# Third and fourth attention of an eight-layer network: one cast and one subtraction per half, a reciprocal in two pieces, the scaling on GpSimd, and another order of the small jobs

## The chip, the cores and the metric

The kernel runs on one core of one Trainium2 chip. The metric is the device time of one execution in microseconds (us). Before the change it is 3304.0 us, the median of three runs (3297.48, 3304.0, 3304.73).

## The reference

The network has four layers, each an attention and a feed-forward part, with a layer norm after each, on 2 x 1024 tokens of 128 channels in fp32. The change lies in the attentions of the last two layers, which one function computes:

```python
# third: 8 heads of 64, one key and value head shared by all; fourth: 16 heads of 64
q = x @ Wq * 64 ** -0.5;  k = x @ Wk;  v = x @ Wv
attn = softmax(q @ k.T, axis=-1)          # 1024 x 1024 per sequence and head
out  = concat_heads(attn @ v) @ Wo
```

## The kernel before, in words

The stage `deep_attention_stage` (L867) runs twice, with 8 and with 16 heads. A job is one head of one sequence: 16 jobs in the third attention, 32 in the fourth. A job has 8 steps, one for each block of 128 rows. Each engine has its own program over all steps, and semaphores tie them together.

**Two passes over the scores.** In pass one (`max_slot`, L1015) PE multiplies a block of 128 queries with all 1024 keys in the fast fp32r format, from values rounded to it ("highs"), into a slot of two PSUM banks. VectorE takes the negated maximum of each row (L1236). Pass two (`score_slot`, L1029) runs LAG = 11 steps later: it computes the scores transposed, keys on the partitions, with four matmuls. The first two are high times high. The other two (L1042) add the cross terms with the "lows" (the exact value minus its high) and the row of maxima. ScalarE takes the exponential (L1173) into one of P_RING = 4 buffers. There are RING = 3 slots, which both passes use in turn: the pass-one slot of a step waits for the exponential two steps back, the pass-two slot for the maximum one step back.

**What happens to the exponentials.** PE multiplies them with the values (`value_products`, L1046, two blocks at every second step; fp32, four passes). GpSimd adds up the eight blocks of a job (L1002, 7 additions). PE sums the result over the partitions with a matrix of ones (`sums`, L1062). VectorE takes the reciprocal (L1206) and multiplies the saved output `out_raw` by it in two halves (L1213, both inputs in SBUF). For each pair of jobs PE applies the output projection in two halves (`project_out`, L1095), and VectorE adds it to `acc_cols` (L1225).

**Operands.** `project` (L1077) gives 64 rows of queries and 64 rows of keys for half of the positions. ScalarE rounds them in two instructions (L1142, L1143), and VectorE takes the lows in two (L1188, L1190). SyncE's queue copies the high halves to where the matmuls need them (`repeat_highs`, L965, two DMAs of 256 KB a job) and the row of maxima (`rows_of`, L972).

**The work bank.** One PSUM bank, `work`, serves the sums, the transposition of the maxima (`turn_max`, L1071), both projections of the operands, the values (`project_values`, L1085) and the output projection. `take_work` (L1008) makes each use wait until the reader of the one before is done. Where a use stands in the step is written out by hand:

```python
    ROWS_AT, SPLIT_AT, VALUES_AT, OUT_AT = 1, (3, 4), (5, 6), (0, 2)
    SAVE_AT, SUMS_AT = 2, 4
```

With LAG = 11, SUMS_AT = 4 falls into step 7 of a job. PE issues sums, then scores, and goes on to the next step. VectorE runs its maximum, then the reciprocal and both multiplications, and only then the maximum of the next step.

Of the kernel before, what the change touches and what calls it, by code (L numbers as in the profile page):

```python
# [35 lines left out]
P = 128  # L36
BATCH = 2
SEQ = 1024
# [828 lines left out]
def deep_attention_stage(nc, per, name, n_heads, v_heads, scale, w_q, w_k, w_v, w_o, plus_x):  # L867
# [17 lines left out]
    with Stage(nc, name) as st:  # L885
# [4 lines left out]
        queries = [st.sb(f"queries{k}", [P, SEQ], F32R) for k in range(BUFS)]  # L890
        keys = [st.sb(f"keys{k}", [P, SEQ], F32R) for k in range(BUFS)]
        queries_b = [st.sb(f"queries_b{k}", [P, SEQ], F32R) for k in range(BUFS)]
# [7 lines left out]
        recip = st.sb("recip", [P, HALF])  # L900
# [8 lines left out]
        keys_in, queries_in, rows_in = st.sem("keys_in"), st.sem("queries_in"), st.sem("rows_in")  # L909
# [32 lines left out]
        def value_tiles(step):  # L942

            n, i = divmod(step, QB)
            g, at = divmod(n, GROUP)
            if n == 0:
                return {0: [0], 1: [1], 2: [2], 5: [3], 6: [4], 7: [5]}.get(i, [])
            if n == 1:
                return {5: [6], 6: [7]}.get(i, [])
            if (g + 1) * GROUP >= JOBS or i not in VALUES_AT:  # L950
                return []
            first, second = {2: (0, 1), 3: (2, None), 4: (3, 4), 5: (5, None), 6: (6, None),
                             7: (7, None)}.get(at, (None, None))
            t = (first, second)[VALUES_AT.index(i)]
            return [] if t is None else [(g + 1) * QB + t]

        @block.sync
        def _(sp):
# [6 lines left out]
            def repeat_highs(n):  # L965

                k = n % BUFS
                sp.wait_ge(rounded, 4 * (n + 1))
                sp.dma_start(keys[k][low, :].bitcast(F32), keys[k][high, :].bitcast(F32)).then_inc(keys_in, 16)
                sp.dma_start(queries_b[k][high, :].bitcast(F32), queries[k][low, :].bitcast(F32)).then_inc(queries_in, 16)  # L970

            def rows_of(n):  # L972

                sp.wait_ge(rows_copied, n + 1)
                sp.dma_start(queries_b[n % BUFS][0:1, :].bitcast(F32), max_rows[n % 2][:, :]).then_inc(rows_in, 16)

            repeat_highs(0)
            sp.wait_ge(rows_set, 3 * BUFS)
            for n in range(JOBS):
                if n + 1 < JOBS:  # L980
                    repeat_highs(n + 1)
# [1608 lines left out]
```

## Time and profile before

| | |
|---|---|
| median of three runs | 3304.0 us |
| profiled execution, device time | 3306.5 us |
| its span | 3304.9 us |
| mean granted clock of TensorE | 0.856 |
| busy: PE, VectorE, ScalarE, GpSimd | 75%, 56%, 36%, 33% of the span |
| third attention, first to last row of maxima | 1262.5 to 1731.0 us |
| fourth attention, the same | 2049.3 to 3049.0 us |

Times are from the start of the span. The busy shares are means over twenty stages of different kinds, so they bound nothing by themselves. The timeline's lines merge neighbouring instructions of a kind: start, length, engine, line, operation, output and inputs, count, and in brackets how long the engine stood idle before and who ended it. Matmuls are pipelined, so the distance of two starts is the cost of a matmul and not its length. An fp32 matmul has two records. Clock 1.00 in a window is 2.4 GHz.

### The profile page before, as it was taken

The numbers are of one execution on the slowest core, as the hardware profiler recorded it, in microseconds if no ns is written. First come the engines' busy times: TensorE is split into PE (matmuls) and PEld (weight loads), VectorE is DVE, ScalarE is ACT, GpSimd is POOL, SyncE is SP. The second block draws the span as 40 slices with busy tenths as digits, with TensorE's granted clock in tenths as the row PEclk, the third lists the DMA queues.
The fourth block names the chain that finished last, engine by engine and source line by source line (L and its number), as shares of the span: only waits on it lengthen the run. The fifth ranks groups of instructions, "written<-read, shape, count | busy, mean of one in ns | idle before, by whom it ended". The sixth has DMA issues, their size and how long they took to land. (4 is left out here: it accounts for less than half of the span.)

```text
span 3304.9 us, 36780 instructions
## 1 busy us (share of the span) xinstructions
PE 2475.9 (75%) x12877; PEld 1413.1 (43%) x12877; DVE 1850.6 (56%) x2504; ACT 1181.1 (36%) x1924; POOL 1102.0 (33%) x676
## 2 busy tenths in 40 slices
PE   4788876599955717877874895887788878787597
PEld 2333334466644604433432782443343434343344
DVE  6888843555532236666664554666656666665311
ACT  1566651466711203333321222333333333333221
POOL 2000000444422233555553001555545454555200
PEclk7999995666767958989986896999989989999798
DMA  2011103100013711000000002000000000000100
GB/s 49 13 20 16 16 3 100 50 26 26 19 51 106 212 25 26 20 14 20 20 7 2 25 15 45 13 20 13 19 14 20 17 16 13 20 20 7 37 0 13
DMA packets 84452, 96.37 MB, mean 29 GB/s; under 512 B 21019, under 2 KB 66148, under 8 KB 84308
## 3 DMA queue, kind: packets, MB, share of 16 engines
q1 hardware_dynamic: 71108, 78.07, 9.2%
q0 software_dynamic: 3888, 8.86, 0.9%
q10 hardware_dynamic: 9312, 7.54, 0.8%
q8 instruction: 88, 1.44, 0.2%
q14 instruction: 56, 0.46, 0.0%
HBM read 45.46 MB, written 16.78 MB: 19 GB/s over the span
## 5 line engine op out<-in xcount | busy, mean ns | idle before, releaser
L1002 POOL TENSOR_TENSOR L_attn_prob_sum<-L_attn_prob_sum,L_attn_probs 128x1024 f32<-128x1024 f32 x288 | 693.5, 2408 | 552.7 <-ACT L_attn_probs L1173 533.8
L1173 ACT ACTIVATE L_attn_probs<-L_attn_slots 128x1024 f32<-128x1024 f32 x384 | 392.6, 1025 | 912.6 <-PE L_attn_slots L1042 885.6
L1236 DVE TENSOR_REDUCE L_attn_neg_max<-L_attn_slots 128x1 fp32r<-128x1024 f32 x384 | 466.8, 1222 | 112.6 <-PE L_attn_slots L1025 106.8
L1057 PE MATMUL L_attn_outs<-L_attn_probs,L_attn_values 128*64 128x512 f32 x1536 | 396.1, 639 | 1.9 <-ACT L_attn_out_raw L1156 1.5
L1025 PE MATMUL L_attn_slots<-L_attn_keys,L_attn_queries 128*128 128x512 f32 x768 | 351.2, 543 | 9.5 <-DMA L_attn_keys<-L_attn_keys 9.1
L1039 PE MATMUL L_attn_slots<-L_attn_queries,L_attn_keys 128*128 128x512 f32 x768 | 278.0, 445 | 100.3 <-DVE L_attn_neg_max L1236 94.4
L811 DVE TENSOR_REDUCE L_attn_part_max<-L_attn_slots 128x2 f32<-128x1024 f32 x256 | 311.4, 1223 | 71.3 <-PE L_attn_slots L616 69.0
L765 ACT ACTIVATE L_attn_probs<-L_attn_slots 128x1024 f32<-128x1024 f32 x256 | 247.6, 1026 | 163.6 <-PE L_attn_slots L616 163.6
L1039 PEld LDWEIGHTS L_attn_slots<-L_attn_queries,L_attn_keys 128*128 128x128 f32 x768 | 136.6, 201 | 289.9 <-issue 136.9
L1042 PE MATMUL L_attn_slots<-L_attn_queries_b,L_attn_keys_b 128*128 128x512 f32 x768 | 255.3, 415 | 0.0
L205 POOL MEMSET L_norm_power<- 128x16 f32 x8 | 0.9, 113 | 750.4 <-POOLq L80 747.3
L1206 DVE RECIPROCAL L_attn_recip<-L_attn_work 128x512 f32<-128x512 f32 x48 | 161.1, 3357 | 101.4 <-PE L_attn_work L1067 101.4
L1188 DVE TENSOR_TENSOR L_attn_queries<-L_attn_work,L_attn_queries 64x512 fp32r<-64x512 f32 x96 | 65.7, 684 | 268.6 <-ACT L_attn_keys L1143 268.6
L1025 PEld LDWEIGHTS L_attn_slots<-L_attn_keys,L_attn_queries 128*128 128x128 f32 x768 | 157.0, 216 | 134.3 <-issue 111.8
L1213 DVE TENSOR_TENSOR L_attn_out_pair<-L_attn_out_raw,L_attn_recip 64x512 f32<-64x512 f32 x96 | 207.4, 2160 | 3.2
L1002 POOL TENSOR_TENSOR L_attn_prob_sum<-L_attn_probs 128x1024 f32<-128x1024 f32 x48 | 113.3, 2360 | 228.5 <-ACT L_attn_probs L1173 228.5
L616 PE MATMUL L_attn_slots<-L_heads_keys,L_heads_queries 64*128 64x512 f32 x512 | 122.7, 477 | 88.1 <-ACT L_attn_probs L765 65.2
L1057 PEld LDWEIGHTS L_attn_outs<-L_attn_probs,L_attn_values 128*64 128x64 f32 x1536 | 98.9, 144 | 204.7 <-issue 184.1
L1081 PE MATMUL L_attn_work<-x_cols,L_attn_w_qk 128*128 128x512 f32 x192 | 110.4, 658 | 91.1 <-DVE L_attn_keys_b L1190 70.2
L1099 PE MATMUL L_attn_work<-L_attn_out_pair,L_attn_w_out 128*128 128x512 f32 x96 | 75.7, 882 | 134.4 <-DVE L_attn_out_pair L1213 132.9
L1042 PEld LDWEIGHTS L_attn_slots<-L_attn_queries_b,L_attn_keys_b 128*128 128x128 f32 x768 | 153.6, 200 | 37.0
L1487 ACT ACTIVATE L_attn_probs<-L_attn_masked,L_attn_neg_max 128x272 f32<-128x272 f32 x256 | 129.8, 511 | 32.9 <-DVE L_attn_neg_max L1559 32.9
(298 smaller groups left out, 3869.7 us busy)
## 6 DMA issues: line engine op xcount, KB each, us to landing
L_attn_keys<-L_attn_keys SPq DMA_DIRECT2D x48, 256.0 KB, 3.1
L_attn_queries_b<-L_attn_queries SPq DMA_DIRECT2D x48, 256.0 KB, 3.7
L_experts_up<-L_ffn_routed_gate_w SPq DMA_DIRECT2D x48, 128.0 KB
L_experts_up<-L_ffn_routed_up_w SPq DMA_DIRECT2D x48, 128.0 KB
L_experts_down<-L_ffn_routed_down_w SPq DMA_DIRECT2D x48, 128.0 KB
L_attn_keys<-L_stack_k SPq DMA_DIRECT2D x32, 128.0 KB
L_attn_queries<-L_stack_q SPq DMA_DIRECT2D x32, 128.0 KB
L_sorted_x<-L_router_zeros SPq DMA_DIRECT2D x1, 3072.0 KB
```

What stands on the lines that cost most here:

```text
L765: nc.scalar.activation(probs[:, v % P_RING, :, h * HALF:(h + 1) * HALF], slots[:, score_place(s) % RING, :, :], ACT.Exp, scale=scale).then ...
L811: nc.vector.tensor_reduce(part_max[n % 2][:, i, :], slots[:, max_place(step) % RING, :, :], AX.X, ALU.max).then_inc(maxed, 1)
L1002: nc.gpsimd.tensor_tensor(prob_sum[n % 2][:, :], first, probs[:, s % P_RING, :], ALU.add).then_inc(summed, 1)
L1025: last = nc.tensor.matmul(slots[:, max_place(m) % RING, c, :], queries[k][:, j * P:(j + 1) * P], keys[k][:, half(c)], start=True, stop=True)
L1039: nc.tensor.matmul(at[:, c, :], keys[k][:, j * P:(j + 1) * P], queries[k][:, half(c)], start=True, stop=False)
L1042: last = nc.tensor.matmul(at[:, c, :], keys_b[k][:, j * P:(j + 1) * P], queries_b[k][:, half(c)], start=False, stop=True)
L1057: last = nc.tensor.matmul(outs[c * D:(c + 1) * D, :], values[g % 2][:, j, at:at + D], probs[:, v % P_RING, half(c)], start=j == 0, stop=j ...
L1173: nc.scalar.activation(probs[:, s % P_RING, :], slots[:, score_place(s) % RING, :, :], ACT.Exp, scale=scale).then_inc(exp_done, 1)
L1206: nc.vector.reciprocal(recip[:, :], work[:, :]).then_inc(recip_done, 1)
L1213: nc.vector.tensor_tensor(out_pair[p % 2][e * D:(e + 1) * D, half(c)], out_raw[m % 2][part, :], recip[part, :], ALU.mult).then_inc(scaled, 1)
L1236: nc.vector.tensor_reduce(neg_max[n % 2][:, i:i + 1], slots[:, max_place(step) % RING, :, :], AX.XY, ALU.max, negate=True).then_inc(maxed, 1)
L1487: last = nc.scalar.activation(probs[r][:, j, :], masked[k][:, j, :], ACT.Exp, scale=scale, bias=neg_max[k][:, j:j + 1], accum_out=sums[k][ ...
```

## The change

In the same stage:

- The rows of queries and keys stay together in one tile `highs`, and their lows in one tile `lows`, so a half needs one rounding on ScalarE and one subtraction on VectorE, each over 128 rows. The operand tiles that the matmuls need besides are filled by DMAs: four of 256 KB a job and one row, in place of two. The first `max_slot` of a job waits for the copies of the keys and the row, and for no lows; the first `score_slot` waits for the lows.
- The reciprocal is taken in two pieces of 256 columns: the first after the maximum of the step, the second after the maximum of the next step. Its result has two buffers.
- The two multiplications go to GpSimd, after its fourth addition of the next job, with waits on its own semaphores before and behind them.
- The uses of the work bank get a step and a place in it (0: after `max_slot`, 1: after the value products, 2: after `score_slot`). BUFS goes from 3 to 4, P_RING from 4 to 5, and there are 13 more empty steps at the end.

```diff
-    BUFS, RING, P_RING = 3, 3, 4
+    BUFS, RING, P_RING = 4, 3, 5
-    ROWS_AT, SPLIT_AT, VALUES_AT, OUT_AT = 1, (3, 4), (5, 6), (0, 2)
-    SAVE_AT, SUMS_AT = 2, 4
-    LAST = N + LAG + QB
+    ROWS_AT, SPLIT_AT, VALUES_AT = (0, 0), ((1, 1), (3, 1)), (7, 2)
+    SUMS_AT, OUT_AT, SCALE_AT = (5, 1), ((7, 1), (0, 2)), 4
+    LAST = N + 4 * QB
...
         def _(sp):
-            def repeat_highs(n):
+            def place_parts(n):
                 k = n % BUFS
-                sp.wait_ge(rounded, 4 * (n + 1))
-                sp.dma_start(keys[k][low, :].bitcast(F32), keys[k][high, :].bitcast(F32)).then_inc(keys_in, 16)
-                sp.dma_start(queries_b[k][high, :].bitcast(F32), queries[k][low, :].bitcast(F32)).then_inc(queries_in, 16)
+                sp.wait_ge(rounded, 2 * (n + 1))
+                for tile in (keys, keys_b):
+                    sp.dma_start(tile[k][low, :].bitcast(F32), highs[k][high, :].bitcast(F32)).then_inc(keys_in, 16)
+                sp.wait_ge(lows_done, 2 * (n + 1))
+                sp.dma_start(keys_b[k][high, :].bitcast(F32), lows[k][high, :].bitcast(F32)).then_inc(lows_in, 16)
+                sp.wait_ge(keys_in, 16 * (3 * n + 2))
+                sp.dma_start(highs[k][D:D + 1, :].bitcast(F32), keys[k][D + 1:D + 2, :].bitcast(F32)).then_inc(keys_in, 16)
+                sp.wait_ge(lows_in, 16 * (2 * n + 1))
+                sp.dma_start(lows[k][high, :].bitcast(F32), highs[k][low, :].bitcast(F32)).then_inc(lows_in, 16)
...
         def _(pool):
+            def scale_out(m, after):
+                p, e = divmod(m, 2)
+                pool.wait_ge(recip_done, 2 * (m + 1))
+                pool.wait_ge(saved, m + 1)
+                pool.wait_ge(summed, after)
+                if p >= 2:
+                    pool.wait_ge(out_done, 2 * (p - 1))
+                for c in range(2):
+                    if m or c:
+                        pool.wait_ge(scaled, 2 * m + c)
+                    part = slice(c * D, (c + 1) * D)
+                    nc.gpsimd.tensor_tensor(out_pair[p % 2][e * D:(e + 1) * D, half(c)], out_raw[m % 2][part, :],
+                                            recip[m % 2][part, :], ALU.mult).then_inc(scaled, 1)
...
+                if i == SCALE_AT and n:
+                    scale_out(n - 1, (QB - 1) * n + i)
+            scale_out(JOBS - 1, (QB - 1) * JOBS)
...
             for step in range(LAST):
                 s = step - LAG
                 if step < N:
                     max_slot(step)
+                between(step, 0)
+                for v in (s - 4, s - 3) if s % 2 == 0 else ():
+                    if 0 <= v < N:
+                        value_products(v)
+                between(step, 1)
                 if 0 <= s < N:
                     score_slot(s)
+                between(step, 2)
...
-                nc.scalar.activation(queries[k][low, half(c)], work[low, :], ACT.Copy).then_inc(rounded, 1)
-                nc.scalar.activation(keys[k][high, half(c)], work[high, :], ACT.Copy).then_inc(rounded, 1)
+                nc.scalar.activation(highs[n % BUFS][:, half(c)], work[:, :], ACT.Copy).then_inc(rounded, 1)
...
+                nc.vector.tensor_tensor(lows[k][:, half(c)], work[:, :], highs[k][:, half(c)].bitcast(F32),
                                         ALU.subtract).then_inc(lows_done, 1)
...
+            def invert(m, c):
+                if c == 0:
+                    dve.wait_ge(sums_done, m + 1)
+                    if m >= 2:
+                        dve.wait_ge(scaled, 2 * (m - 1))
+                part = slice(c * (HALF // 2), (c + 1) * (HALF // 2))
+                nc.vector.reciprocal(recip[m % 2][:, part], work[:, part]).then_inc(recip_done, 1)
...
+                for m in sums_at(step - 1, SUMS_AT[1]):
+                    invert(m, 1)
```

`between(step, place)` on PE issues, in this order, what the tables put there: output projection, sums, transposition, projection of the next job, values. ScalarE and VectorE have the matching readers. On VectorE the maximum of a step always comes first. In the first 16 steps the values stand at steps 0, 2, 4, 5, 6, 7, 13 and 15; later there is one value tile a job (in the third attention only for jobs 2 to 9, in the fourth for jobs 2 to 25). Sums of job n - 2 stand in step 5 of job n.

## Rows read from the trace of the kernel before

**Rows 1.** Windows of two jobs: length, busy us (instructions) by engine, granted clock, DMA share, GB/s
```profile
2498.40:2533.50 35.10, 28.16 (x94) 13.99 (x93) 21.32 (x17) 11.42 (x14) 16.79 (x7) 0.86 0.06 16
2533.50:2563.10 29.60, 23.82 (x93) 11.91 (x92) 21.07 (x17) 10.94 (x13) 16.80 (x7) 1.00 0.07 18
```

**Rows 2.** Waits of PE, 2100 to 3000 us: total us, times, longest
```profile
PE L_attn_work L1099 <- DVE L_attn_out_pair L1213: 77.6, 14, 5.6
...
PE L_attn_slots L1039 <- DVE L_attn_neg_max L1236: 59.9, 14, 4.3
...
PE L_attn_work L1081 <- DVE L_attn_keys_b L1190: 39.6, 28, 1.4
```

**Rows 3.** Timeline of the second half of a job with an output projection
```profile
2522.10 4.46 DVE L1213 TENSOR_TENSOR L_attn_out_pair<-L_attn_out_raw,L_attn_recip 64x512 f32<-64x512 f32 x2
...
2526.71 2.05 PE L1099 MATMUL L_attn_work<-L_attn_out_pair,L_attn_w_out 128*128 128x512 f32 x2 [5.54 <-DVE L_attn_out_pair L1213]
```

**Rows 4.** One line each: shortest, median and longest ns, first and last start
```profile
L1213 DVE TENSOR_TENSOR L_attn_out_pair<-L_attn_out_raw,L_attn_recip x96: 684/1752/2760, 1309.0 to 3081.1; 64x512 f32<-64x512 f32 x96
...
L1188 DVE TENSOR_TENSOR L_attn_queries<-L_attn_work,L_attn_queries x96: 683/684/685, 1235.0 to 3001.0; 64x512 fp32r<-64x512 f32 x96
...
L1225 DVE TENSOR_TENSOR L_attn_acc_cols<-L_attn_work,L_attn_acc_cols x40: 690/691/693, 1411.4 to 3086.9; 128x512 f32<-128x512 f32 x40
...
L1206 DVE RECIPROCAL L_attn_recip<-L_attn_work x48: 3356/3357/3359, 1305.6 to 3077.0; 128x512 f32<-128x512 f32 x48
```

**Rows 5.** The copy of the maxima, third attention, then fourth: one a job
```profile
L1198 DVE COPY L_attn_max_rows<-L_attn_work x16: 269/279/280, 1262.5 to 1731.0; 8x128 f32<-8x128 f32 x16
...
L1198 DVE COPY L_attn_max_rows<-L_attn_work x32: 269/279/280, 2049.3 to 3049.0; 8x128 f32<-8x128 f32 x32
```

**Rows 6.** Timeline, third attention: pass one at two steps with value products
```profile
1707.53 0.64 PE L1025 MATMUL L_attn_slots<-L_attn_keys,L_attn_queries 128*128 128x512 f32 x2
...
1712.39 0.62 PE L1025 MATMUL L_attn_slots<-L_attn_keys,L_attn_queries 128*128 128x512 f32 x2
```

**Rows 7.** Timeline of PE alone, fourth attention, at full clock
```profile
2551.82 1.03 PE L1067 MATMUL L_attn_work<-L_attn_prob_sum,L_attn_ones 128*64 128x512 f32 x4
2552.78 0.73 PE L1039 MATMUL L_attn_slots<-L_attn_queries,L_attn_keys 128*128 128x512 f32 x2
...
2553.82 0.62 PE L1025 MATMUL L_attn_slots<-L_attn_keys,L_attn_queries 128*128 128x512 f32 x2
2554.27 0.62 PE L1039 MATMUL L_attn_slots<-L_attn_queries,L_attn_keys 128*128 128x512 f32 x2
...
2569.53 1.02 PE L1081 MATMUL L_attn_work<-x_cols,L_attn_w_qk 128*128 128x512 f32 x2
...
2570.85 0.62 PE L1039 MATMUL L_attn_slots<-L_attn_queries,L_attn_keys 128*128 128x512 f32 x2
```

**Rows 8.** Costliest groups: busy us, mean ns of one; and the line of the value copies
```profile
L1236 DVE TENSOR_REDUCE L_attn_neg_max<-L_attn_slots 128x1 fp32r<-128x1024 f32 x384 | 466.8, 1222 | 112.6 <-PE L_attn_slots L1025 106.8
...
L1173 ACT ACTIVATE L_attn_probs<-L_attn_slots 128x1024 f32<-128x1024 f32 x384 | 392.6, 1025 | 912.6 <-PE L_attn_slots L1042 885.6
...
L1149 ACT ACTIVATE L_attn_values<-L_attn_work x48: 217/597/608, 1244.7 to 2777.5; 128x512 f32<-128x512 f32 x32, 128x64 f32<-128x64 f32 x16
```

**Rows 9.** GpSimd: the additions, a multiplication of the second attention, the last additions
```profile
L1002 POOL TENSOR_TENSOR L_attn_prob_sum<-L_attn_prob_sum,L_attn_probs 128x1024 f32<-128x1024 f32 x288 | 693.5, 2408 | 552.7 <-ACT L_attn_probs L1173 533.8
...
L1384 POOL TENSOR_TENSOR L_attn_probs<-L_attn_probs,L_attn_inverse x128: 1037/1039/1042, 617.0 to 913.3; 128x512 f32<-128x512 f32 x128
...
3064.46 10.40 POOL L1002 TENSOR_TENSOR L_attn_prob_sum<-L_attn_prob_sum,L_attn_probs 128x1024 f32<-128x1024 f32 x4 [0.74 <-ACT L_attn_probs L1173]
```

**Rows 10.** DMA issues: KB each, us to landing; and a wait for the row of maxima
```profile
L_attn_keys<-L_attn_keys SPq DMA_DIRECT2D x48, 256.0 KB, 3.1
L_attn_queries_b<-L_attn_queries SPq DMA_DIRECT2D x48, 256.0 KB, 3.7
...
2051.51 1.19 PE L1039 MATMUL L_attn_slots<-L_attn_queries,L_attn_keys 128*128 128x512 f32 x2 [2.45 <-DMA L_attn_queries_b<-L_attn_max_rows]
```

More of the change, by code:

```diff
@@ L899, in deep_attention_stage @@
         out_raw = [st.sb(f"out_raw{k}", [P, HALF]) for k in range(2)]
[L900 removed]
+        recip = [st.sb(f"recip{k}", [P, HALF]) for k in range(2)]
         out_pair = [st.sb(f"out_pair{k}", [P, SEQ]) for k in range(2)]
@@ L1104, in _, with between @@
                 project(0, c)
-            pe.wait_ge(rows_set, 3 * BUFS)
+            pe.wait_ge(rows_set, 2 * BUFS)
             pe.wait_ge(ones_set, 1)
+            def between(step, place):
+                for p, c in out_at(step, place):
+                    project_out(p, c)
+                for m in sums_at(step, place):
+                    sums(m)
+                for n in rows_at(step, place):
+                    turn_max(n)
+                for n, c in split_at(step, place):
+                    project(n, c)
+                for x in values_at(step, place):
+                    project_values(x)
             for step in range(LAST):
-                n, i = divmod(step, QB)
                 s = step - LAG
@@ L1165, in _, with between @@
                 round_high(0, c)
+            def between(step, place):
+                for n, c in split_at(step, place):
+                    round_high(n, c)
+                for x in values_at(step, place):
+                    copy_values(x)
             for step in range(LAST):
-                n, i = divmod(step, QB)
                 s = step - LAG
+                between(step, 0)
+                if s % QB == 2 and QB <= s < N + QB:
+                    save(s // QB - 1)
+                between(step, 1)
                 if 0 <= s < N:
@@ L1174, in _ @@
                                          scale=scale).then_inc(exp_done, 1)
-                if s >= QB and s % QB == SAVE_AT:
-                    save(s // QB - 1)
-                if i in SPLIT_AT and n + 1 < JOBS:
-                    round_high(n + 1, SPLIT_AT.index(i))
-                for x in value_tiles(step):
-                    copy_values(x)
+                between(step, 2)
         @block.vector
@@ L1237, in _ @@
                                             ALU.max, negate=True).then_inc(maxed, 1)
[L1238 to L1245 removed]
+                for m in sums_at(step - 1, SUMS_AT[1]):
+                    invert(m, 1)
+                for place in range(3):
+                    for p, c in out_at(step, place):
+                        add_out(p, c)
+                    for m in sums_at(step, place):
+                        invert(m, 0)
+                    for n in rows_at(step, place):
+                        copy_rows(n)
+                    for n, c in split_at(step, place):
+                        take_lows(n, c)
             for c in range(CHUNKS):
```

121 lines of the change are left out of this document (47 added, 74 removed).

## The prediction

> **What bounds the kernel now.** I read the windows of two neighbouring jobs of the fourth attention first [rows 1]. The one without an output projection takes 29.6 us, the one with it 35.1 us. PE is busy for 80% of either, the most of any engine; VectorE has 21.3 us, GpSimd 16.8, ScalarE 11.4. The engine with the most work still stands idle for 6 to 7 us a job, so the next view is who ends its waits [rows 2]. Over 28 jobs there are three: a wait of up to 5.6 us in every second job, in which the output projection waits for VectorE's multiplication; a wait of up to 4.3 us in the other jobs, in which pass two waits for a maximum; and 1.4 us in every job, in which the second operand projection waits until the lows of the first have been read out of the work bank. The timeline shows the first two to be the same thing [rows 3]: in step 7 VectorE does reciprocal and two multiplications in a row, 3.36 and 4.46 us, and the maximum that PE needs next stands behind them. The multiplications alone would be short. Their shortest time is 0.68 us, their median 1.75, their longest 2.76, while the subtractions of the same shape, with one input in PSUM, never leave 0.68 [rows 4]. The long ones wait for something, and GpSimd's additions run beside them.
>
> A stall costs twice: the job with the longer stall shows a granted clock of 0.86, the other 1.00 [rows 1]. Of the clock's two levels, 2.4 and 1.2 GHz, 0.86 means 28% of 35.1 us at the lower, 9.8 us. Some 5.5 of these lie in the stall itself, the other 4.3 do work at half speed and cost 2.15 us.
>
> **What a job costs now.** From the first to the last copy of the maxima there are 15 intervals in 468.5 us in the third attention and 31 in 999.7 us in the fourth [rows 5]: 31.2 and 32.25 us a job.
>
> **The change part by part.** What is left is PE's own work, if every wait goes. Two steps (two pass-one slots, two pass-two slots, one round of value products) take 4.86 us [rows 6], with a short wait for the exponential in it: 19.4 us a job. Sums take 0.96 us, the distance of its start to the next [rows 7]. An operand projection takes 0.87 us: 1.32 with a pass-one slot behind it, less 0.45 for that [rows 7]. Two of them are 1.74 us, the output projection is one a job on average, 0.87, and a value tile in the fourth attention is as large: 24 of 32 jobs have one, 0.65 on average. In the third it is an eighth as wide and comes in half of the jobs, 0.05. The transposition has a quarter of a projection's columns, 0.2. Sum: 23.85 us in the fourth, 23.25 in the third.
>
> *Reciprocal in two pieces.* Two of 1.68 us if the time goes by columns (3.36 for 512, rows 4); bounds 1.68 and 3.36 each, and I take the lower, as the multiplications and subtractions that differ only in rows (64 or 128) show time going by columns. The first now stands in step 5, the second in step 6 behind its maximum. By step 5's clock (0 when its pass one starts) sums end at 3.3, the piece runs to 5.2, the maximum of step 6 (1.22 us, rows 8) to 6.4, the second piece to 8.1. Pass two of step 7 needs the maximum of step 6 and comes at about 8.1: no wait. The output projection needs the bank: at 8.1 too, 0.1 us. The 4 to 5.5 us stalls go, and with them the half clock.
>
> *Scaling on GpSimd.* No row has this instruction. Below it is bounded by the 128 x 512 multiplication at 1.04 us, above by a whole addition of twice the columns, 2.41 [rows 9]. I take 1.2, half an addition, since it is the same kind with half the columns. Beside seven additions (16.8 us, rows 1) GpSimd then has 19 us and at the upper bound 21.7 of 24.8: hidden. Its readers are the output projections, which come a job later. Behind the multiplications three additions of the same job queue; with P_RING = 5 an exponential waits for the addition five blocks back, which by the same count is done about 2 us before.
>
> *One rounding and one subtraction.* 128 rows cost as much as 64: 0.69 against 0.68 us [rows 4]. This takes 1.4 us a job from VectorE and as much or less from ScalarE, off the path once the projections stand two steps apart. Then the 1.4 us wait [rows 2] goes too.
>
> *Copies.* SyncE's queue has for each job two copies of the keys, a copy of the key lows, a row, a copy for the lows; three landings follow one another. A copy lands in 3.1 to 3.7 us, and PE waited 2.45 us for a row [rows 10]. From the second rounding the first pass-one slot of the next job is some 12 us away, and its copies need 1 + 3.7 + 2.45 = 7.2 us. With both copies taking double it is 10.9: hidden still. The row of maxima is behind these in the queue; the last copy is issued before the job's end, so it is free.
>
> *The work bank.* Where values stand in step 7, the transposition of step 0 waits for exponential and copy, 1.02 + 0.60 us [rows 8] and the steps between engines, 0.2 us together; PE has 0.87 + 0.45 us of other work: 0.5 to 0.8 us in 24 of 32 jobs. The third attention has a short copy (0.22) but nothing beside it: about 1 us in half of the jobs. That is 0.5 us a job in both. I add 0.1 for the bank at step 7 and 0.3 for what I don't see: 24.8 and 24.15 us a job.
>
> *Ends of the stage.* The first pass-one slot now stands behind two landings in a row (+2.45) but a shorter first turn of the bank (-1.3), and the first job's projections stall less (about -2). At the end GpSimd is last already, with 10.4 us for four additions [rows 9]; the multiplications of the last two jobs put 3.2 us there. Together +2 us a stage.
>
> **Sum.** 31 x (32.25 - 24.8) = 231 us, 15 x (31.2 - 24.15) = 106 us, less 4: 333 us. The profiled execution took 3306.5 us (span 3304.9), the median of the runs is 2.5 us lower: 3306.5 - 333 - 2.5 = 2971 us. A second way gives the same: 32.25 less the waits, (5.54 + 4.28)/2 + 1.4 = 6.3, less 2.15/2 for the clock, is 24.9.
>
> **Rivals.** (a) *GpSimd sets the pace*, 13%. Additions and multiplications come in bursts, and at 2.41 us each for the multiplications it is at 88% load before any wait between its instructions. For: it already ended a 2.4 us wait of ScalarE now and then. Against: it would have to be 3.6 us a multiplication to be the bound outright. At 2 us a job of late exponentials: 2971 + 46 x 2 = 3063 us.
>
> (b) *Moving work between VectorE and GpSimd gains nothing*, 5%. VectorE's instructions would wait for GpSimd's as the multiplications do now, so that 4.46 us of 7.4 stay before the maxima: 46 x 3.0 = 137 us gained, 3167 us. Against it stand the subtractions and additions to `acc_cols`, which never leave 0.68 to 0.69 us over 136 instructions [rows 4]. The Trainium skill says as much as (b) (Perfetto Trace Analysis, Optimizing Scalar/DVE Operations): the two share an SBUF read port, so offloading between them might not help. Another page of the skill (SBUF — State Buffer, Who interferes with whom) restricts this to VectorE instructions with two SBUF inputs or in a two-port mode. By that rule the multiplications were the only ones to wait here and none is left after; the trace agrees, 1.75 us median against 0.68.
>
> (c) *A half reciprocal costs a whole one*, 3%. Then the second piece ends 3.4 us later and the maxima behind it too: 46 x 3.7 = 170 us of the gain go, 3141 us.
>
> (d) *Slower: the landings in SyncE's queue*, 5%. Nothing of `rows_of` is issued before two landings in a row. From the second rounding to the first pass-two slot of the next job there are about 19 us, and a gain of 7 would be eaten at 26, so 13 us for each landing decide. At 15 us it is 46 x 4 = 184 us over the old time, 3488 us. Twice the copies at 7% DMA load [rows 1] speak against it.
>
> (e) The gain is eaten by something I have not named: 3%, two thirds of it within 0.2%.
>
> **How the numbers follow.** The forecast has 71%. Its own range: no waits at all is 0.9 us a job less, 2930 us; 1.5 us a job more is 3040. Taking in most of (a) gives 2925 to 3075, which leaves out (b) to (e) and some of the forecast's own spread. A measurement here can tell 0.2%, 6.6 us, from no change. Faster is 71 + 13 + 5 + 3 = 92%, the same 2%, slower 6%.
>
> **What would show it.** Windows of a job: 24 to 26 us, PE busy over 90%, clock near 1.00 in both kinds of job. In PE's waits the lines behind the multiplication and the lows gone, small ones of the transposition for ScalarE in their place. VectorE's busy time down by about 6 us a job, GpSimd's up by 2.4. Waits of ScalarE or PE ended by GpSimd would show (a), half reciprocals over 2 us (c), PE waiting for a DMA at each job's start (d). A job above 27 us makes the forecast wrong, even if the sign is right.

## The result, and the profile after

The kernel after takes 2918.2 us (median of four runs, 2911.6 to 2927.9) against 3304.1 us before: the ratio is 0.884, 95% interval 0.881 to 0.887, a gain of 386 us. I had forecast 2971 us with a range of 2925 to 3075. The sign and the stall named as the bound came out, but the time lies 7 us below the range.

The profiled execution of after took 2917.0 us. The windows of two neighbouring jobs of the fourth attention, from one transposition of the maxima to the next (columns as in [rows 1]):

```profile
2462.30:2486.60 24.30, 24.05 (x93) 12.08 (x93) 15.15 (x15) 10.55 (x12) 19.44 (x10) 1.00 0.20 44
2486.60:2511.15 24.55, 24.21 (x93) 12.08 (x93) 15.13 (x15) 10.48 (x12) 18.87 (x10) 1.00 0.21 44
```

PE is busy for 99% of a job, at full clock in both, where it was 80% at 0.86 and 1.00 [rows 1]. VectorE has 6.1 us a job less, GpSimd 2.4 more. Lines of the waits of PE, 2100 to 2700 us (DVE is VectorE, ACT ScalarE, POOL GpSimd; PEld is the weight load ahead of a matmul; its waits overlap the matmul before, so they cost less than they show):

```profile
PEld L_attn_work L1121 <- ACT L_attn_values L1197: 11.7, 17, 0.7
...
PE L_attn_work L1113 <- POOL L_attn_prob_sum L1044: 8.2, 2, 4.7
...
PE L_attn_work L1145 <- POOL L_attn_out_pair L1029: 6.2, 1, 6.2
...
PE L_attn_work L1121 <- ACT L_attn_values L1197: 4.3, 17, 0.3
...
PE L_attn_work L1145 <- DVE L_attn_max_rows L1249: 1.4, 3, 0.5
```

The three waits of [rows 2] are gone. The three waits that end with GpSimd lie in the last two jobs, at 2663.10, 2685.62 and 2693.82 us. What is left in the middle is the transposition behind the value copy, and small waits of the output projection. One line each (columns as in [rows 4]) for the multiplication, the half reciprocal, and the one subtraction, in both attentions, and for the copy of the maxima in the third and then in the fourth:

```profile
L1029 POOL TENSOR_TENSOR L_attn_out_pair<-L_attn_out_raw,L_attn_recip x96: 1256/1267/1302, 1285.3 to 2692.4; 64x512 f32<-64x512 f32 x96
L1258 DVE RECIPROCAL L_attn_recip<-L_attn_work x96: 1694/1750/1759, 1275.5 to 2689.3; 128x256 f32<-128x256 f32 x96
L1241 DVE TENSOR_TENSOR L_attn_lows<-L_attn_work,L_attn_highs x96: 680/691/693, 1218.0 to 2615.3; 128x512 fp32r<-128x512 f32 x96
L1249 DVE COPY L_attn_max_rows<-L_attn_work x16: 268/269/279, 1243.6 to 1586.9; 8x128 f32<-8x128 f32 x16
L1249 DVE COPY L_attn_max_rows<-L_attn_work x32: 268/268/279, 1911.0 to 2649.0; 8x128 f32<-8x128 f32 x32
```

**A yardstick.** The stages before the third attention are the same in every kernel here, yet they do not always take the same time (last section). So I compare kernels by the *stage length*: from the first operand projection to the last transposition of `acc_cols`. "A job" is the mean interval between two copies of the maxima, and "ends" is what lies outside these intervals.

| us | before | after |
|---|---|---|
| start of the third attention | 1231.7 | 1215.3 |
| third attention: length; a job; ends | 539.6; 31.23; 71.1 | 422.3; 22.89; 79.0 |
| fourth attention: the same | 1076.3; 32.25; 76.6 | 822.1; 23.81; 84.1 |
| both lengths | 1615.9 | 1244.4 |

Of the 389.5 us between the profiled executions 371.5 come from the two attentions, 16.4 from ahead of the third, in code that the change does not touch, and about 2 from the code behind the fourth. (Between the two attentions after is 0.4 us longer.) At the end of the fourth attention GpSimd is last (timeline of PE):

```profile
2679.44 1.46 PE L1103 MATMUL L_attn_outs<-L_attn_probs,L_attn_values 128*64 128x512 f32 x6
2685.62 1.97 PE L1113 MATMUL L_attn_work<-L_attn_prob_sum,L_attn_ones 128*64 128x512 f32 x4 [4.72 <-POOL L_attn_prob_sum L1044]
2693.82 2.05 PE L1145 MATMUL L_attn_work<-L_attn_out_pair,L_attn_w_out 128*128 128x512 f32 x2 [6.23 <-POOL L_attn_out_pair L1029]
```

### The profile page after: what moved, and what is told of

The parts are those of the page before. It is cut to its first block and busy times, and to the rows that moved or that the text cites. A ratio compares the mean times of both kernels' runs of the same rounds, so it can differ in the third digit from the quotient of the medians.

```text
span 2915.4 us, 36864 instructions
## 1 busy us (share of the span) xinstructions
PE 2342.9 (80%) x12877; PEld 1347.7 (46%) x12877; DVE 1566.1 (54%) x2360; ACT 1134.6 (39%) x1828; POOL 1212.6 (42%) x770
## 5 line engine op out<-in xcount | busy, mean ns | idle before, releaser
L1084 PE MATMUL L_attn_slots<-L_attn_highs,L_attn_keys 128*128 128x512 f32 x768 | 296.4, 467 | 0.0
L1069 PE MATMUL L_attn_slots<-L_attn_keys,L_attn_highs 128*128 128x512 f32 x768 | 269.4, 433 | 17.5 <-DMA L_attn_highs<-L_attn_keys 13.6
L1087 PE MATMUL L_attn_slots<-L_attn_lows,L_attn_keys_b 128*128 128x512 f32 x768 | 241.5, 396 | 0.0
L1258 DVE RECIPROCAL L_attn_recip<-L_attn_work 128x256 f32<-128x256 f32 x96 | 167.4, 1748 | 123.6 <-PE L_attn_work L1113 123.6
L1084 PEld LDWEIGHTS L_attn_slots<-L_attn_highs,L_attn_keys 128*128 128x128 f32 x768 | 135.4, 190 | 132.1 <-issue 114.9
L1241 DVE TENSOR_TENSOR L_attn_lows<-L_attn_work,L_attn_highs 128x512 fp32r<-128x512 f32 x96 | 66.3, 691 | 234.0 <-ACT L_attn_highs L1191 234.0
L1069 PEld LDWEIGHTS L_attn_slots<-L_attn_keys,L_attn_highs 128*128 128x128 f32 x768 | 135.1, 191 | 88.9 <-issue 48.6
L1191 ACT ACTIVATE L_attn_highs<-L_attn_work 128x512 fp32r<-128x512 f32 x96 | 57.4, 598 | 270.8 <-PE L_attn_work L1127 270.8
L1087 PEld LDWEIGHTS L_attn_slots<-L_attn_lows,L_attn_keys_b 128*128 128x128 f32 x768 | 144.8, 189 | 33.2
L714 PE MATMUL L_attn_outs<-L_attn_probs,L_heads_values 128*32 128x256 f32 x2048 | 137.8, 387 | 2.0 <-ACT L_attn_probs L765 0.8
```

The costliest lines, as they stand in the source:

```text
L714: last = nc.tensor.matmul(outs[32 * c:32 * (c + 1), e, :], heads.values[:, b * QB + k, 2 * p + e, :], probs[:, v % P_RING, e, c * 2 * P:(c ...
L1069: last = nc.tensor.matmul(slots[:, max_place(m) % RING, c, :], highs[k][:, j * P:(j + 1) * P], keys[k][:, half(c)], start=True, stop=True)
L1084: nc.tensor.matmul(at[:, c, :], keys[k][:, j * P:(j + 1) * P], highs[k][:, half(c)], start=True, stop=False)
L1087: last = nc.tensor.matmul(at[:, c, :], keys_b[k][:, j * P:(j + 1) * P], lows[k][:, half(c)], start=False, stop=True)
L1258: nc.vector.reciprocal(recip[m % 2][:, part], work[:, part]).then_inc(recip_done, 1)
```

## The experiments

Eleven kernels ran. "Both" is the sum of the two stage lengths of the profiled execution; ratios are against the kernel before, with 95% intervals.

| kernel | ratio | third a job | fourth a job | both |
|---|---|---|---|---|
| after, again | 0.889 [0.885, 0.892] | 22.89 | 23.81 | 1245.8 |
| multiplications back on VectorE | 0.929 [0.924, 0.935] | 26.51 | 27.02 | 1386.3 |
| whole reciprocal | 0.887 [0.881, 0.893] | 22.95 | 23.81 | 1248.8 |
| projections one step apart | 0.893 [0.888, 0.898] | 23.30 | 24.14 | 1265.4 |
| two roundings, two subtractions | 0.902 [0.899, 0.906] | 23.46 | 24.40 | 1287.5 |
| four buffers of exponentials | 0.889 [0.885, 0.893] | 22.91 | 23.81 | 1245.0 |
| multiplications twice | 0.903 [0.900, 0.906] | 23.63 | 24.31 | 1289.5 |
| before, multiplications on GpSimd | 0.971 [0.966, 0.975] | 29.25 | 30.03 | 1524.8 |
| the same, output projection later | 0.916 [0.912, 0.921] | 25.04 | 25.75 | 1331.7 |
| values at step 2 | 0.883 [0.878, 0.888] | 22.69 | 23.57 | 1236.9 |
| values at step 2, last job on VectorE | 0.883 [0.880, 0.887] | 22.62 | 23.58 | 1223.9 |

### How far it repeats

> The changed kernel itself, once more, for how far its stages repeat. If a stage's length is a matter of the order of work alone, the third and fourth attention last 1244.4 us together within 2 us; the start of the third attention may differ by up to 20 us from the 1215 seen, as it has done in kernels that are the same up to there.

The kernel after, once more: 1245.8 us against 1244.4, and the same 22.89 and 23.81 us a job. The start of the third attention was 1209.1 us. The 1.4 us lie behind the last copy of the third attention, 50.7 us at a granted clock of 0.83 and 52.1 us at 0.80. In two kernels below, the whole reciprocal and the values at step 2, this part took 54 us at a clock of 0.78. So a few hundredths of a us a job can be told apart, but only about 3 us of the two stages together, and this from one repetition.

### One part of the change undone

**The multiplications back on VectorE**, right behind the second piece of the reciprocal.

```diff
...
-                if i == SCALE_AT and n:
-                    scale_out(n - 1, (QB - 1) * n + i)
-            scale_out(JOBS - 1, (QB - 1) * JOBS)
...
                 for m in sums_at(step - 1, SUMS_AT[1]):
                     invert(m, 1)
+                    scale_out(m)
```

> The changed kernel with both multiplications back on VectorE, behind the second piece of the reciprocal in step 6; all else is kept. The two changed stages, from the first operand projection to the last transposition, take 422.3 + 822.1 us in the changed kernel. Theory 1 (what PE waited for was the maximum behind the multiplications, and GpSimd's additions make these long): the multiplications take about 2.2 us each again, the maximum of step 7 comes 4.4 us later, PE waits 3 to 4 us a job in pass two of the next step and part of the job runs at half clock: 46 x 4 to 6 us = 180 to 280 us over the changed kernel, 3100 to 3200 us. Theory 2 (it was the work bank's order that gave the gain, the multiplications are cheap once they stand away from the reciprocal): less than 50 us over it, below 2970 us.

Both: 1386.3 us, 141.9 more, 3.2 to 3.6 us a job. That is between the two theories: well above theory 2's 50 us, below theory 1's 180. It says something else too: with the multiplications left on VectorE, the rest of the change alone still gains 229.6 of the 371.5 us. VectorE's timeline shows the cause of before in small: the multiplications beside GpSimd's additions take 3.48 us for two, and the maximum comes late.

```profile
2408.40 1.74 DVE L1238 RECIPROCAL L_attn_recip<-L_attn_work 128x256 f32<-128x256 f32 x1
2410.18 3.48 DVE L1249 TENSOR_TENSOR L_attn_out_pair<-L_attn_out_raw,L_attn_recip 64x512 f32<-64x512 f32 x2
2413.68 2.36 DVE L1272 TENSOR_REDUCE L_attn_neg_max<-L_attn_slots 128x1 fp32r<-128x1024 f32 x2
```

PE then stood idle for that maximum. In other jobs it waited for the addition to `acc_cols`, which stands behind the multiplications as well (PE's timeline, then waits of 2100 to 2700 us):

```profile
2415.06 0.27 PE L1101 MATMUL L_attn_work<-identity,L_attn_neg_max 128*8 128x128 f32 x1 [2.16 <-DVE L_attn_neg_max L1272]
```
```profile
PE L_attn_work L1118 <- DVE L_attn_acc_cols L1261: 28.1, 9, 3.1
PE L_attn_work L1101 <- DVE L_attn_neg_max L1272: 24.7, 11, 3.0
```

**The reciprocal whole.** One instruction of 512 columns instead of two of 256.

```diff
-                part = slice(c * (HALF // 2), (c + 1) * (HALF // 2))
-                nc.vector.reciprocal(recip[m % 2][:, part], work[:, part]).then_inc(recip_done, 1)
+                nc.vector.reciprocal(recip[m % 2][:, :], work[:, :]).then_inc(recip_done, 2)
...
-                for m in sums_at(step - 1, SUMS_AT[1]):
-                    invert(m, 1)
```

> The changed kernel with the reciprocal in one instruction of 512 columns in step 5. Theory 1 (by the hand count of step 5 to 7, the piece ends at 6.9 us and the maximum of step 6 at 8.1, when pass two of step 7 comes): the split is worth nothing to 0.4 us a job, 0 to 20 us, 2915 to 2940 us. Theory 2 (the split is what keeps the maxima ahead): 3.36 us in one piece delays a maximum that PE needs, 1.5 us or more a job, 2985 us or more, and PE waits for the maximum show in the trace.

Both: 1248.8 us, 4.4 more, and per job 0.06 and 0.00. With the multiplications gone, 3.36 us in a row fit before the next maximum is needed. Of the 4.4 us 3.2 lie behind the last copy of the third attention, where the granted clock was 0.78 against 0.83. So the split bought at most 4 us, and about 1 if that clock is scatter.

**The projections one step apart.** As before the change: (3, 2) and (4, 2).

```diff
-    ROWS_AT, SPLIT_AT, VALUES_AT = (0, 0), ((1, 1), (3, 1)), (7, 2)
+    ROWS_AT, SPLIT_AT, VALUES_AT = (0, 0), ((3, 2), (4, 2)), (7, 2)
...
-        FIRST_VALUES = ((0, 2), (2, 2), (4, 2), (5, 2), (6, 2), (7, 2), (13, 2), (15, 2))
+        FIRST_VALUES = ((0, 2), (1, 2), (2, 2), (5, 2), (6, 2), (7, 2), (13, 2), (15, 2))
```

> The changed kernel with the two operand projections of a job at the ends of steps 3 and 4, as in the kernel before. Theory 1 (the bank turns round in the rounding and the subtraction, 0.60 + 0.69 us and the ways between, of which one pass-one slot of PE hides part): PE waits about 1.2 us a job for the lows, 46 x 1.2 = 55 us, 2970 us. Theory 2 (the merged cast and subtraction already removed this wait): within 15 us of the changed kernel, 2905 to 2935 us.

Both: 1265.4 us, 21 more, 0.33 to 0.41 us a job. It lies between the theories: the bank is late for the second projection in each job, but only by half a microsecond, where two roundings and two subtractions made it 1.4 [rows 2].

```profile
PEld L_attn_work L1127 <- DVE L_attn_lows L1241: 11.8, 23, 0.5
```

**Two roundings and two subtractions of 64 rows.**

```diff
-                nc.scalar.activation(highs[n % BUFS][:, half(c)], work[:, :], ACT.Copy).then_inc(rounded, 1)
+                for part in (low, high):
+                    last = nc.scalar.activation(highs[n % BUFS][part, half(c)], work[part, :], ACT.Copy)
+                last.then_inc(rounded, 1)
```

and the subtraction in the same way.

> The changed kernel with two roundings and two subtractions of 64 rows for each half, as before, in the new places and tiles. Theory 1 (with the projections two steps apart nobody waits for them): the two stages take 1244 us as in the changed kernel, at most 10 us more. Theory 2 (the merging itself is on the path): 0.6 to 1.3 us a job more, 28 to 60 us.

Both: 1287.5 us, 43.1 more, so the merging is on the path. The jobs are 0.57 and 0.60 us longer, 27 us in all; the other 16 lie in the ends, where the part ahead of the first copy took 34.0 and 38.2 us instead of 28.3 and 31.4. ScalarE's timeline, and PE's right behind it:

```profile
2299.76 1.20 ACT L1192 ACTIVATE L_attn_highs<-L_attn_work 64x512 fp32r<-64x512 f32 x2 [2.67 <-PE L_attn_work L1127]
2300.98 2.12 ACT L1233 ACTIVATE L_attn_probs<-L_attn_slots 128x1024 f32<-128x1024 f32 x2
```
```profile
2301.41 0.63 PE L1087 MATMUL L_attn_slots<-L_attn_lows,L_attn_keys_b 128*128 128x512 f32 x2
2302.06 0.73 PE L1069 MATMUL L_attn_slots<-L_attn_keys,L_attn_highs 128*128 128x512 f32 x2
```

The exponential stands behind the two roundings, and the pass-one slot at 2302.06 starts 0.65 us after the matmuls before it instead of 0.46: it waited for a slot to be read. The value products behind it start 0.66 us later instead of 0.57. That is 0.3 us for each of the two projections of a job, which is what a job grew by. The weight load ahead of this slot waits for an exponential about as often as in the kernel after, but for twice as long (2100 to 2700 us, after, then this kernel):

```profile
PEld L_attn_slots L1069 <- ACT L_attn_probs L1231: 11.6, 69, 0.2
```
```profile
PEld L_attn_slots L1069 <- ACT L_attn_probs L1233: 26.4, 74, 0.5
```

Rounding and subtraction were undone together; the wait points at the rounding, but no run has one of them alone.

**Four buffers of exponentials instead of five.** (`P_RING = 4`.)

> The changed kernel with four buffers for the exponentials, not five. Theory 1 (GpSimd has 19.4 us of work in 23.8 and comes in bursts behind its multiplications, the fifth buffer takes them up): ScalarE waits for GpSimd once or twice a job, 0.5 to 2 us a job, 20 to 90 us more. Theory 2 (the slack is there with four): within 10 us of 1244 us for the two stages.

Both: 1245.0 us, 0.6 more. The fifth buffer is worth nothing that can be seen.

### GpSimd's load

```diff
+                    nc.gpsimd.tensor_tensor(spare[:, :], out_raw[m % 2][part, :], recip[m % 2][part, :],
+                                            ALU.mult).then_inc(spared, 1)
+                    pool.wait_ge(spared, 2 * m + c + 1)
```

Each multiplication is done twice, the first time into a tile that nobody reads.

> The changed kernel with each multiplication on GpSimd done twice, the first into a spare tile: 2.6 us more a job, 22 us of work in 23.8. Theory 1 (GpSimd has slack and five buffers cover the burst): the two stages take 1244 to 1260 us. Theory 2 (GpSimd is close to setting the pace, rival a of the prediction): 1 us or more a job, 1290 us or more, with waits of ScalarE for GpSimd.

Both: 1289.5 us, 45.1 more: 0.50 to 0.74 us a job for 2.5 us of work, 27 us in all, and 18 in the ends. That is between the theories again: the total comes near theory 2's 1290, but a job is less than 1 us longer. So GpSimd isn't the bound of the kernel after, but it is near: at 21.7 us of 24 a job, my upper bound in the prediction, the sums wait for the additions:

```profile
PE L_attn_work L1118 <- POOL L_attn_prob_sum L1049: 10.1, 13, 1.8
```

### One part of the change alone

**The kernel before with the multiplications on GpSimd**, behind its fifth addition, and two buffers for the reciprocal.

```diff
                 first = probs[:, (s - 1) % P_RING, :] if i == 1 else prob_sum[n % 2][:, :]
                 nc.gpsimd.tensor_tensor(prob_sum[n % 2][:, :], first, probs[:, s % P_RING, :], ALU.add).then_inc(summed, 1)
+                if i == 5 and n:
+                    scale_out(n - 1, (QB - 1) * n + i)
...
```

> The kernel before with one part of the change: the multiplications on GpSimd, behind its fifth addition, and two buffers for the reciprocal. Theory 1 (the stalls are the 4.46 us of multiplications ahead of the maximum, and the reciprocal of 3.36 us in step 7 is mostly covered): of the waits of 4.9 us a job most go with their half clock, the two stages take 46 x 4.5 to 6 us = 210 to 275 us less than 1615.9, 3030 to 3095 us. Theory 2 (the reciprocal in step 7 alone makes the maximum late, and the rest of the gain needs the new places): 46 x 2 to 3.5 us = 90 to 160 us less, 3145 to 3215 us.

Both: 1524.8 us, 91.1 less than before. The number is within theory 2's, but for another reason than either gave. The jobs in which nothing waits for the multiplications have lost their stall: 25.5 us (transpositions at 2396.84 and 2422.29) where the next job takes 35.4 us (to 2457.64). In that one the projection stands in the step behind the sums, and now waits there for GpSimd:

```profile
2451.09 2.05 PE L1119 MATMUL L_attn_work<-L_attn_out_pair,L_attn_w_out 128*128 128x512 f32 x2 [7.53 <-POOL L_attn_out_pair L1004]
```

That is longer than the 5.54 us of [rows 3]. Over 2100 to 2700 us:

```profile
PE L_attn_work L1119 <- POOL L_attn_out_pair L1004: 75.6, 10, 7.8
```

**The same, with both output projections one job later.**

```diff
-                if i in OUT_AT and n >= 4 and n % 2 == 0:
-                    project_out((n - 4) // 2, OUT_AT.index(i))
+                if i in OUT_AT and n >= 5 and n % 2:
+                    project_out((n - 5) // 2, OUT_AT.index(i))
```

> The kernel before with the multiplications on GpSimd, as in the run that lasted 1524.8 us in its two stages, and in addition both output projections of a pair one job later (a job without them changes place with one that has them). No cast, subtraction, tile, reciprocal or other place is changed. Theory 1 (in that run TensorE waited up to 7.8 us a pair for GpSimd's multiplications since the projections stood right behind the sums of the pair's second job): that wait goes, every job takes the 24.6 us or so of the jobs that had no output projection, plus 2 us of work in every second one, so 25.5 us on the mean and two stages of about 1280 to 1340 us; nearly all of what the change gained is then in where the multiplications and the output projections stand. Theory 2 (the wait only moves to another place, since GpSimd is behind by a job): 1450 us and more.

Both: 1331.7 us, a further 193.1 less. Theory 1 holds, at the upper end of its numbers. Multiplications on GpSimd and the output projection out of their way are together worth 284 us of the 371.5 when they come first. That is no share of the gain: the rest of the change, when it comes first, is worth 229.6, and the two overlap. The output projection a job later, with the multiplications still on VectorE, was not run, so what it is worth alone stays open. What is left in PE's waits of this kernel, 2100 to 2700 us:

```profile
PE L_attn_work L1101 <- DVE L_attn_keys_b L1210: 32.6, 23, 1.4
PE L_attn_work L1119 <- DVE L_attn_recip L1225: 10.5, 11, 1.0
```

1.4 us a job for the lows and 1.0 us a pair for the reciprocal are 1.9 us a job. A job of this kernel is 2.15 and 1.95 us longer than one of after, 93 us in all, and its ends are 5 us shorter: 87.3 us. So these two waits are most of what the rest of the change removes. Undone one at a time in the kernel after, the merged rounding and subtraction cost 43 us and the distance of the projections 21; such amounts need not add up.

### Two versions beyond the change

**The value projection at step 2**, away from the transposition.

```diff
-    ROWS_AT, SPLIT_AT, VALUES_AT = (0, 0), ((1, 1), (3, 1)), (7, 2)
+    ROWS_AT, SPLIT_AT, VALUES_AT = (0, 0), ((1, 1), (3, 1)), (2, 2)
```

> The changed kernel with the value tile of a job at the end of step 2, between the two operand projections, not at the end of step 7, where the transposition of the maxima waits for ScalarE to copy it. Theory 1 (that wait is real, 0.76 us between two matmuls in the trace of the changed kernel, in 24 jobs of the fourth and 8 of the third): the fourth stage is 18 us and the third 6 to 8 us shorter, 2890 to 2900 us. Theory 2 (the wait only moves, as the second projection then waits for the value copy behind the exponential of step 2): no shorter than 5 us, 2910 to 2925 us.

Both: 1236.9 us, 7.5 less, against a forecast of 24 to 26. The jobs are 0.24 us shorter in the fourth attention and 0.19 in the third, 10 us in all; the part behind the last copy of the third is 3.3 us longer, at a granted clock of 0.78 against 0.83. The wait of the transposition for the value copy is gone from the list, but it had cost less than I read. The timeline of after shows it for the fourth attention: the transposition starts 1.30 us after the slot ahead of it where 0.87 us are matmuls.

```profile
2461.04 1.03 PE L1069 MATMUL L_attn_slots<-L_attn_keys,L_attn_highs 128*128 128x512 f32 x2
2462.34 0.27 PE L1121 MATMUL L_attn_work<-identity,L_attn_neg_max 128*8 128x128 f32 x1 [0.28 <-ACT L_attn_values L1197]
```

A part of the gain went into the next wait, that of the output projection for the copy of the maxima, 0.5 us in every second job, where after had it 3 times:

```profile
PE L_attn_work L1145 <- DVE L_attn_max_rows L1249: 5.1, 11, 0.5
```

**In addition the last job's multiplications on VectorE**, where GpSimd is last; those of the job before it then stand behind GpSimd's additions, not between them.

```diff
...
-                if i == SCALE_AT and n:
+                if i == SCALE_AT and n and n < JOBS - 1:
                     scale_out(n - 1, (QB - 1) * n + i)
-            scale_out(JOBS - 1, (QB - 1) * JOBS)
+            scale_out(JOBS - 2, (QB - 1) * JOBS)
...
                     invert(m, 1)
+                    if m == JOBS - 1:
+                        scale_last(m)
```

> The changed kernel with the value projection at step 2 (as in the run before that had only this) and with the multiplications of a stage's last job on VectorE, right behind its reciprocal, instead of on GpSimd behind the last additions. By the rows after the change the last two multiplications take 1.3 us each on GpSimd and wait for a reciprocal; on VectorE, with GpSimd idle by then, about 0.7 each. Theory 1 (the tail is a chain of reciprocal, multiplications and output projection): each of the two stages ends about 1.2 us earlier than in the run with the value projection alone, so the two stages together last 1233 to 1236 us against 1236.9, and about 1244 in the changed kernel. Theory 2 (the stage ends at the additions of GpSimd, and the multiplications of the last job but one still stand behind them): nothing, 1237 us. The time is some 8 to 11 us below the changed kernel's by theory 1, some 7 by theory 2.

Both: 1223.9 us, 13.0 less than with the value projection alone. I had expected 1 to 4. Not only the multiplications got shorter: with nothing between them the additions are done sooner as well. PE's waits at the end are 1.91 and 5.00 us, after 4.72 and 6.23:

```profile
2685.92 1.08 PE L1113 MATMUL L_attn_work<-L_attn_prob_sum,L_attn_ones 128*64 128x512 f32 x4 [1.91 <-POOL L_attn_prob_sum L1044]
2691.99 2.04 PE L1145 MATMUL L_attn_work<-L_attn_out_pair,L_attn_w_out 128*128 128x512 f32 x2 [5.00 <-DVE L_attn_out_pair L1270]
```

With GpSimd done, the four multiplications that went back to VectorE take their shortest time, where in the kernel before the median was 1.75 us [rows 4]:

```profile
L1270 DVE TENSOR_TENSOR L_attn_out_pair<-L_attn_out_raw,L_attn_recip x4: 685/687/690, 1639.0 to 2691.2; 64x512 f32<-64x512 f32 x4
```

It is the shortest of all by stage length, 20.5 us below after. By run time it took 2907.7 us in six runs, the kernel after 2917.9 on the same chip, so 10 us less; the two ranges overlap (2895.0 to 2916.1 and 2914.0 to 2930.8), and in the profiled executions its third attention started 24 us later.

## Why the prediction was right and wrong

**What bounded the kernel: right.** The stalls behind the multiplications were the main cost. With the multiplications and the output projections moved, 284 us went; with only the multiplications back on VectorE 142 came back. It is not 371.5 that came back, because in their new place the multiplications hurt less: the longest wait behind them in the fourth attention is 3.5 us and not 5.6. The half clock went together with the stalls (from the first to the last copy of the fourth attention the granted clock was 0.91 before and 1.00 after); what it cost by itself no run separates.

**The step that failed: the size of a job.** I had 24.15 and 24.8 us; it is 22.89 and 23.81. Over 15 and 31 intervals that is 18.9 and 30.7 us, 50 of the 56 us between the forecast gain and the measured one. About half comes from where the sum was used, half from two of its terms:

- *Short intervals taken for full jobs.* The 24.15 and 24.8 us are sums for a full job, and I took them off a mean over all intervals. But pass two begins only at step 11, so the first interval lacks some of its work, and the last one has no next job whose operands are projected. In the fourth attention after the change:

```profile
1910.97 0.27 DVE L1249 COPY L_attn_max_rows<-L_attn_work 8x128 f32<-8x128 f32 x1
1927.85 0.27 DVE L1249 COPY L_attn_max_rows<-L_attn_work 8x128 f32<-8x128 f32 x1
...
2628.57 0.27 DVE L1249 COPY L_attn_max_rows<-L_attn_work 8x128 f32<-8x128 f32 x1
2649.01 0.28 DVE L1249 COPY L_attn_max_rows<-L_attn_work 8x128 f32<-8x128 f32 x1 [0.51 <-PE L_attn_work L1121]
```

  The first interval is 16.88 us, the last 20.44, and the 29 between them are 24.16 on the mean. In the third attention these are 16.71, 20.45 and 23.55 us. The four short intervals are 23 us below what I gave them.
- *A pair of steps*, 4.86 us, from a single distance [rows 6] in which I had seen a short wait and left it in. After the change the same distance with sums in it runs from 2304.82 to 2310.52 us:

```profile
2304.82 0.62 PE L1069 MATMUL L_attn_slots<-L_attn_keys,L_attn_highs 128*128 128x512 f32 x2
...
2307.14 1.03 PE L1113 MATMUL L_attn_work<-L_attn_prob_sum,L_attn_ones 128*64 128x512 f32 x4
2308.09 0.72 PE L1084 MATMUL L_attn_slots<-L_attn_highs,L_attn_keys 128*128 128x512 f32 x2
...
2310.52 0.62 PE L1069 MATMUL L_attn_slots<-L_attn_keys,L_attn_highs 128*128 128x512 f32 x2
```

  5.70 - 0.96 = 4.74 us. Four times 0.12 is 0.48 us a job, 20 us over the 42 full jobs.
- *The transposition's wait*, 0.5 us a job in both attentions. It is 0.43 us in 24 of 32 jobs of the fourth, 0.33 on average, and in the third up to 0.5 us, 4.5 us in all, 0.28 a job.

The term for the bank and what I don't see, 0.4 us, was about right. With 4.74 the prediction's terms give 23.38 us without waits in the fourth and 22.78 in the third; with 0.33 and 0.28 for the transposition a full job has 0.45 us left in the fourth and 0.49 in the third. Some 0.2 of it are the two operand projections, at 0.98 us each where I had 0.87, by two starts with one of them between (5.72 - 4.74):

```profile
2322.48 0.65 PE L1069 MATMUL L_attn_slots<-L_attn_keys,L_attn_highs 128*128 128x512 f32 x2
...
2324.92 1.13 PE L1127 MATMUL L_attn_work<-x_cols,L_attn_w_qk 128*128 128x512 f32 x2
...
2328.20 0.63 PE L1069 MATMUL L_attn_slots<-L_attn_keys,L_attn_highs 128*128 128x512 f32 x2
```

The rest stays open.

**Ends of the stage: wrong, the other way.** Forecast +2 us a stage, measured +7.9 and +7.5. In the fourth attention the part ahead of the first copy of the maxima got shorter, 36.4 to 31.4 us, and the part behind the last one longer, 40.2 to 52.7; some of both is that the copy stands a step earlier in its job. The tail was counted as two multiplications. It also has the wait for the last reciprocal, and additions that are late because multiplications stand between them; the last experiment took 6.9 and 5.4 us of the ends back, some 3 of the 6.9 perhaps by the clock.

**Code that the change doesn't touch: left out.** 16.4 us of the difference come from ahead of the third attention. I had put this at nothing and given the range nothing for it. With the job 0.48 us shorter, these 16 us and the 23 of the short intervals, a kernel with no waits at all would have stood near 2870 us, not at the 2930 on which I built the low end.

**Two pieces of the reciprocal.** 1.75 us each (forecast 1.68, so it goes by columns: right), and as forecast there was no wait. But splitting it was not what removed one; the whole one costs at most 4 us in all.

**One rounding, one subtraction: wrong in part.** Each costs what one of 64 rows does (0.60 and 0.69 us): right. "Off the path once the projections stand two steps apart" was wrong. I had looked at the bank alone; ScalarE's queue has the exponential behind the rounding. Undoing both the rounding and the subtraction costs 43 us over the two stages.

**The other steps.** The multiplication takes 1.27 us on GpSimd, where I took 1.2. The copies land in 2.8 to 4.2 us, and once a stage is under way nobody waits for them, as forecast; each stage's first job waits 6.8 us for them. The fifth buffer did nothing, as its count had said.

**The rivals.** (a) GpSimd does not set the pace, but 2.5 us a job more begin to hold up the sums: this rival was near. (b) It did not happen: the move gained. By the Trainium skill (Perfetto Trace Analysis, Optimizing Scalar/DVE Operations) offloading between these two engines might not help; here it took 91 us off the kernel before, and 142 us came on when it was undone. By the other page of the Trainium skill (SBUF — State Buffer, Who interferes with whom) only VectorE instructions with two inputs in SBUF, or in a two-port mode, wait. The traces agree: with both inputs in SBUF 1.74 us on the mean of the pair shown beside GpSimd's additions and 0.69 with GpSimd done, and the subtractions from PSUM 0.69 at most in all 96. (c) and (d) did not happen.

## What to carry to other kernels

When a long instruction leaves an engine, look at who reads its result, and how soon. The same move gave 91 us with the reader in the next step, and together with the reader a job later 284 us. Don't add up what parts are worth: here the order in which they come decides (142 or 91 us for the same one). A merged instruction is worth looking up in every queue that it stands in, not only in the buffer that it frees. And where a stage will be bound by one engine, take its durations from a stretch with no wait in it, more than once, use the sum for full jobs alone, and put the scatter of the code around the stage into the range.

## What the runs showed of the hardware

The granted clock of the second attention, whose code is the same in all kernels, differs from run to run. Its windows of 60 us from 600 to 900 us, before and then after:

```profile
660.00:720.00 60.00, 57.70 (x462) 40.06 (x462) 34.23 (x68) 37.67 (x118) 26.08 (x31) 0.67 0.10 27
...
840.00:900.00 60.00, 55.88 (x501) 39.35 (x502) 37.15 (x73) 41.09 (x129) 28.18 (x33) 0.77 0.07 22
```
```profile
660.00:720.00 60.00, 54.94 (x505) 38.59 (x502) 38.38 (x76) 40.61 (x129) 28.88 (x34) 0.80 0.11 32
...
840.00:900.00 60.00, 53.36 (x583) 37.07 (x582) 35.57 (x70) 46.99 (x148) 34.40 (x40) 0.91 0.06 18
```

In the same time the run with the higher clock issues 9 and 16% more matmuls. Over the profiled executions the third attention started between 1208.9 and 1234.6 us, 26 us apart, almost 1% of the kernel. The jobs of the two attentions, at clock 0.99 and 1.00, repeated within 0.01 us each, and the two stages within 1.4 us.
